# Order of the two epilogue branches in the product stages of a triangle multiplication

### What does this kernel compute?

```python
def _tri_mul(z, outgoing, ...):
    zn = _layer_norm(z, ln_in_w, ln_in_b)
    a = jax.nn.sigmoid(zn @ w_ag + b_ag) * (zn @ w_ap + b_ap)
    b = jax.nn.sigmoid(zn @ w_bg + b_bg) * (zn @ w_bp + b_bp)
    if outgoing:
        p = jnp.einsum('bijc,bkjc->bikc', a, b)
    else:
        p = jnp.einsum('bjic,bjkc->bikc', a, b)
    p = _layer_norm(p, ln_out_w, ln_out_b) @ w_z + b_z
    g = jax.nn.sigmoid(zn @ w_g + b_g)
    return p * g
for idx, outgoing in enumerate((True, False)):
    z = z + _tri_mul(z, outgoing, ...)
```

### What was edited?

Four places in `triangle_product` change their order; no instruction is added or removed. VectorE normalises x ahead of p; ScalarE copies the transposed x ahead of the transposed p; TensorE transposes x ahead of p; and TensorE runs the gate product ahead of the output product. The waits move along with the work they belong to.

```diff
 (VectorE, slot)
                     if s.has(1):
-                        dve.wait_ge(pT_done, s.group(1))
-                        normalise(1 - b, s.place(1), s.group(2))
                         buf = (j + 1) % SLOTS
                         dve.wait_ge(x_loaded[buf], s.x_uses(1) * 16)
                         dve.wait_ge(xT_done, s.group(1))
                         normalise_x(1 - b, buf, s.place(1), act_share(quarter))
+                        dve.wait_ge(pT_done, s.group(1))
+                        normalise(1 - b, s.place(1), s.group(2))
 (ScalarE)
                 def copy(b, count):
+                    act.wait_ge(xT_done, count)
+                    nc.scalar.activation(xT[b][:].rearrange("p a b -> p (a b)"), bank_X[:], ACT.Identity, bias=one_col[:, 0:1]).then_inc(xT_copied, 1)
                     act.wait_ge(pT_done, count)
                     nc.scalar.activation(pT[b][:].rearrange("p a b -> p (a b)"), bank_T[:], ACT.Identity, bias=one_col[:, 0:1]).then_inc(pT_copied, 1)
-                    act.wait_ge(xT_done, count)
-                    nc.scalar.activation(xT[b][:].rearrange("p a b -> p (a b)"), bank_X[:], ACT.Identity, bias=one_col[:, 0:1]).then_inc(xT_copied, 1)
 (TensorE)
                 def turn(b, count):
-                    for normal, bank_, normal_set, turned in ((pn[b], bank_T, pn_set, pT_done), (xn[b], bank_X, xn_set, xT_done)):
+                    for normal, bank_, normal_set, turned in ((xn[b], bank_X, xn_set, xT_done), (pn[b], bank_T, pn_set, pT_done)):
...
 (TensorE, slot)
+                        pe.wait_ge(xT_copied, s.group(1))
+                        pe.wait_ge(gate_set, s.group(-1) + GATE_AHEAD)
+                        for k in range(GK):
+                            last = nc.tensor.matmul(bank_g[b][:, k * D:(k + 1) * D], xT[b][:, k, :], w[:, 1], start=True, stop=True)
+                        last.then_inc(g_done, 1)
                         pe.wait_ge(pT_copied, s.group(1))
                         pe.wait_ge(gated_set, s.group(-1) + GATED_AHEAD)
                         for k in range(GK):
                             last = nc.tensor.matmul(bank_z[b][:, k * D:(k + 1) * D], pT[b][:, k, :], w[:, 0], start=True, stop=True)
                         last.then_inc(z_done, 1)
-                        pe.wait_ge(xT_copied, s.group(1))
-                        pe.wait_ge(gate_set, s.group(-1) + GATE_AHEAD)
-                        for k in range(GK):
-                            last = nc.tensor.matmul(bank_g[b][:, k * D:(k + 1) * D], xT[b][:, k, :], w[:, 1], start=True, stop=True)
-                        last.then_inc(g_done, 1)
```

### Where does the old version spend its time?

One profiled execution on the slowest core, in us unless ns is written; L12 is line 12 of the kernel. 1 busy time (PEld: TensorE's weight loads), 2 busy tenths in 40 slices (PEclk: granted clock), 3 DMA queues, 4 the chain that ended last, 5 costly groups with the idle time before them and its releaser, 6 DMA issues. The chain is left out here.

```text
span 4494.1 us, 121554 instructions
## 1 busy us (share of the span) xinstructions
PE 4084.1 (91%) x35360; PEld 3364.3 (75%) x35360; DVE 2974.4 (66%) x10981; ACT 3164.0 (70%) x6214; POOL 1884.9 (42%) x3120
## 2 busy tenths in 40 slices
PE   7999999999999999999799958999969996799998
PEld 5777777677777777677577748999857785699997
DVE  4665665665666665665699924777769996177778
ACT  4666666666666666666699935777769996377777
POOL 4333343333333334333344402555554442055556
PEclk8999999999999999999899979999989998899999
DMA  4555555555555555555388879999636776999984
GB/s 115 142 142 147 143 142 146 143 142 146 145 142 144 145 141 145 146 142 136 109 232 234 232 251 344 334 341 334 215 122 204 229 230 208 351 340 334 334 293 137
DMA packets 728658, 910.16 MB, mean 203 GB/s; under 512 B 49056, under 2 KB 413088, under 8 KB 724384
## 3 DMA queue, kind: packets, MB, share of 16 engines
q1 hardware_dynamic: 728480, 908.26, 67.5%
HBM read 471.87 MB, written 234.88 MB: 157 GB/s over the span
## 5 line engine op out<-in xcount | busy, mean ns | idle before, releaser
L251 DVE TENSOR_REDUCE at_row_max<-at_bank_s 128x2 f32<-128x512 f32 x1024 | 701.8, 685 | 293.2 <-PE at_bank_s L368 293.0
L317 ACT ACTIVATE at_pT<-at_bank_sT 128x512 f32<-128x512 f32 x1024 | 581.8, 597 | 42.2 <-PE at_bank_sT L380 35.7
L380 PE MATMUL at_bank_sT<-at_packed 128*128 128x256 f32 x2048 | 520.8, 336 | 0.7 <-ACT at_pT L317 0.5
L225 POOL TENSOR_TENSOR at_var_eps<-at_mean_var,at_eps 128x2 f32<-128x2 f32 x256 | 50.4, 197 | 1083.4 <-DVE at_mean_var L298 1083.4
L324 ACT ACTIVATE at_parts<-at_bank_kq 128x1024 fp32r<-128x1024 f32 x256 | 262.3, 1024 | 303.2 <-PE at_bank_kq L404 303.2
L368 PE MATMUL at_bank_s<-at_packed 96*128 96x256 f32 x2048 | 425.4, 307 | 10.4 <-DMA at_packed<-at_parts 1.0
L219 POOL TENSOR_SCALAR at_xn<-at_x_in,at_mean_var,at_rstd 128x128 f32<-128x128 f32 x512 | 404.1, 798 | 0.5
L292 DVE RECIPROCAL at_recip<-at_bank_o 128x8 f32<-128x8 f32 x256 | 53.1, 208 | 521.7 <-PE at_bank_o L453 521.7
L380 PEld LDWEIGHTS at_bank_sT<-at_packed 128*128 128x128 f32 x2048 | 328.5, 190 | 43.7 <-issue 2.0
L337 ACT ACTIVATE at_heads<-at_bank_o 128x512 f32<-128x512 f32 x256 | 152.8, 597 | 280.1 <-PE at_bank_o L388 280.1
L368 PEld LDWEIGHTS at_bank_s<-at_packed 96*128 96x128 f32 x2048 | 313.8, 191 | 41.7 <-issue 22.4
(11 more groups left out here) (206 smaller groups left out, 11428.9 us busy)
## 6 DMA issues: line engine op xcount, KB each, us to landing
at_packed<-at_parts SPq DMA_DIRECT2D x1024, 192.0 KB, 3.3
ab<-po_ab_out SPq DMA_DIRECT2D x16, 4096.0 KB, 23.3
to_a_in<-ab SPq DMA_DIRECT2D x128, 512.0 KB, 5.2
to_b_in<-ab SPq DMA_DIRECT2D x128, 512.0 KB, 6.8
ab<-pi_ab_out SPq DMA_DIRECT2D x16, 4096.0 KB, 23.6
ti_a_in<-ab SPq DMA_DIRECT2D x128, 512.0 KB, 5.1
ti_b_in<-ab SPq DMA_DIRECT2D x128, 512.0 KB, 6.9
at_x_in<-in_x SPq DMA_DIRECT2D x256, 128.0 KB, 2.9
```

The lines of the kernel that those rows point to most:

```text
L251: nc.vector.tensor_reduce(row_max[s.buf(0)][:, :, h], bank_s[h % 2][:].rearrange("p (t k) -> p t k", t=QT), AX_X, ALU.max).then_inc(row_ma ...
L317: nc.scalar.activation(pT[s.buf(-1)][pair][:, t, :, :].rearrange("p h q -> p (h q)"), bank_sT[t][:], ACT.Exp, scale=SCALE).then_inc(p_set, 1)
L380: last = nc.tensor.matmul(bank_sT[t][:, i * T:(i + 1) * T], packed[b][:, h, KEYS, t * P:(t + 1) * P], packed[b][:, h, QUERIES, :], start=T ...
```

### What were the times without the change?

| what | before |
|---|---|
| median of 3 runs | 4492.48 us (4492.17 to 4494.28) |
| the profiled execution's own time | 4495.93 us |
| its span in the profile | 4494.1 us |
| TensorE busy, whole span | 4084.1 us (91%) |
| VectorE busy, whole span | 2974.4 us (66%) |
| ScalarE busy, whole span | 3164.0 us (70%) |
| GpSimd busy, whole span | 1884.9 us (42%) |

### What did the forecast say?

TensorE was taken to bound the quarters beside products, a two-group loop the last quarters. Of 20 us saved in the last quarters 18 were taken, plus 2 us from the others: 4472 us, range 4460 to 4484.

### What happened to the run time?

Change in run time: +0.96%.

The changed kernel takes 4537.28 us (median of 4 runs, 4534.46 to 4538.48) against 4493.38 us for the kernel before on the same chip (4492.17 to 4496.69). The ratio is 1.0096, 95% interval 1.0078 to 1.0113: slower, by about 44 us. The profiled executions span 4494.1 and 4532.8 us, 38.7 us apart; that of the changed kernel is the fastest of its four runs.

A forecast was written before the change was run, and what follows sets the result against it.

The forecast's parts named there:

- The last quarter: Last quarter of each product stage, epilogue alone: 0.32 us saved on each of 64 groups, 20 us, of which 18 taken.
- a loop over two groups: Last quarter: sigmoid, gating, statistics, p, output and gate product, next sigmoid bound it, 3.62 us a group; about 3.0 after.
- TensorE and ScalarE in turn: Last quarter after the change, next limit: both products 1.86, transposes of x 0.66, copy 0.69, hand-overs 0.09; 3.30 us.
- TensorE bounds them: Quarters beside tile products: TensorE sets the time, busy 97.78 of 100 us, 845 matmuls of 0.116 us each.
- I expect at most 2 us there: Quarters beside tile products: reordering removes none of TensorE's work, so the gain there is 2 us at most.
- The way to slower that was named: Beside products, p normalised last: its transposes hold TensorE 0.15 us in 192 groups, 29 us, about 4503 us; slower 0.04.

### Why was the prediction wrong?

**The last quarter, right in size.** The last quarter of each stage has no tile products beside it. The prediction took a loop over two groups, from the sigmoid through gating, p and the output product back to the sigmoid, as its limit, 3.62 us a group. It expected 3.30 with the gate product first, set by TensorE and ScalarE in turn (both products, transposes of x, copy of x), worth 18 to 20 us. Measured: 3.63 before, 3.33 after, 19.2 us over the two stages. Gating, which had waited 0.63 us for the sigmoid, no longer did. That this chain alone sets the 3.33 us is not shown: ScalarE's scaling of x ended only 0.11 us before the transposes of x started (4491.30 and 4491.41 us), so a chain through it is as long.

**The quarters beside tile products, wrong, and this decided it.** The step that failed is "TensorE bounds them", so "I expect at most 2 us there". TensorE was indeed full there: within a quarter it was busy 100.00 of 100 us before. (The 2.2 us of idle time in the window that the prediction read, 97.78 busy of 100, all lie at the end of a quarter.) But a second limit of the same length ran beside its own work, a ring: tile products, ScalarE's gather of them, ScalarE's scaling of two columns of x, transposes of x, next tile products. It took 4.54 us, and TensorE's own work takes the same: with the ring cut, a group took 4.55. With x transposed first, the transposes of p, 0.44 us, move from a place where they filled TensorE's wait for ScalarE to one behind it. The ring becomes 4.93 us, TensorE stands idle about 0.36 us in each group, and the six quarters take 956.7 us instead of 897.8. That is 58.9 us lost against 19.2 gained, and the kernel went from 4493.4 to 4537.3 us.

The main cause is thus the order of the two transposes on TensorE behind ScalarE's order of gather and scaling. Three runs show it. The kernel before, with only the transposes exchanged, took 4592.3 us against 4496.3, and 4.93 us a group. The full change with only the transposes put back took 4509.3 us, and 4.59 a group. The full change with ScalarE scaling x ahead of the gather took 4471.1 us, 4.55 a group beside products and 3.33 in the last quarter.

**The way to slower that was named, also wrong.** The prediction's way to slower was p normalised last on VectorE, with its transposes then holding TensorE, 29 us. With VectorE's old order put back alone in the changed kernel, the groups beside products stayed at 4.93 us and the kernel took 4552.6 us, longer than the 4537.3 of the change whole. The branch that came late was x, the one moved ahead. The prediction counted VectorE's columns of x; ScalarE's columns, which stood behind the gather in ScalarE's own order, were in none of its terms.

**Why a ready input did not help, and what the busy shares showed.** In a step of the changed kernel VectorE was done with p at 2968.03 us and TensorE stood idle from about 2968.6 to 2968.97, yet the transposes of p still ran behind those of x. The Trainium skill, page "TensorE: Matmul & The Clock Gate", section "Step-by-step: what each phase is for", says that weight loads can be drawn ahead while matmuls keep their program order. The trace agrees on the order of the matmuls.

In 100 us within a quarter the matmuls' busy time fell from 100.00 to 95.92 us with the change and the weight loads' from 99.31 to 92.69, while the matmuls done fell from 874 to 812, by 7.1%. The page "Perfetto Trace Analysis" of the Trainium skill, section "Identifying the Most-Contended Engine", says to judge TensorE's headroom by the busy share of its weight loads, or by its share of peak arithmetic, and not by the busy share of its matmuls. The trace agrees: the loads' share fell by 6.7% and shows nearly the whole loss, the matmuls' by 4.1%. Neither share before showed that the ring was as long as TensorE's work.

### What carries over to other kernels?

When instructions change places on a full engine, list what each of them waits for on every engine that makes its input, and follow that engine's own program order back; if the way leads to the full engine's previous work, add up the ring with the new order. A high busy share and no recorded waits don't mean slack: here two limits of 4.54 us lay on one another, and 0.44 us of moved work came out as 0.35 us in each of some 168 groups. Take the window that is to show the slack from within one stretch of steady work: one that reaches over the end of a quarter showed 2% of idle time where the steady groups had none. Work that waits for nothing late belongs ahead of the work that does, and what another engine needs early should not stand behind a gather of what was just computed.

### What did the runs show of the hardware?

In these traces the time of VectorE's column instructions (one instruction scales one column) goes with their place. In the kernel before, the four columns of p came right behind the statistics and took 1.32 us, the two of x behind them 0.60. In the changed kernel, with x first, the two columns of x took 0.81 us and the four of p 1.11. The sum, 1.92, is the same; the first one behind the statistics carries about 0.2 us more in its record, up to 0.55 us where the others have about 0.34. No run shows what that time is.
